# A product with zeros behind each pair of second score products in the decaying attention of a 12-sublayer decoder

## The chip, the cores and the metric

## The reference

The model is four layers of three sublayers each, numbered 0 to 11, on x of 4 x 512 x 256. The change is in sublayer 3, an attention with 16 heads of 16 whose keys and values come out of a latent of 64 and whose scores decay with distance:

```python
q = x @ W_q
k = x @ W_k
v = x @ W_v
latent_kv = (k + v) @ W_down_kv
k_rec = (latent_kv @ W_up_k)
v_rec = (latent_kv @ W_up_v)
...
scores = jnp.einsum('bhqd,bhkd->bhqk', qh, k_rec) / math.sqrt(d)
decay = jnp.exp(-LAMBDA_DECAY * jnp.abs(t[:, None] - t[None, :]))
scores = scores * decay[None, None, :, :]
attn = jax.nn.softmax(scores, axis=-1)
out = jnp.einsum('bhqk,bhkd->bhqd', attn, v_rec)
```

## The kernel before

All sublayers are written into one program, one instruction queue to an engine, with semaphores between them. `turned_attention` writes sublayers 3, 4, 6, 7 and 9; the flag `decay` is set for sublayer 3 alone. It computes the scores twice. First with queries on the partitions (`maxima_pair`, L351): VectorE reduces them to a maximum for each query (L574). Then turned, with keys on the partitions (`turned_pair`, L376): these second products go through the decay (VectorE, L585, `scale`), have the maxima subtracted by a product of 4 rows that adds onto the same banks (`subtract_maxima`, L395), and are exponentiated by ScalarE (`weights`, L503). `values` (L407) multiplies the exponentials with the values, eight executed products for two steps.

The work is a loop over sequences b (four, with a lead-in and a lead-out) and, in each, over 64 units i in steps of two; a step is a pair of heads at one block of 128 keys. So there are 32 steps to a sequence and 128 in sublayer 3. A pair takes two of eight PSUM banks; first and second products share six of them in turn, so a step waits for the banks of earlier ones. The order on TensorE is written out by hand and is the same in each step: the first products of a pair 12 steps ahead, the subtraction for the pair of the step before, the second products, `values` in every second step, and then a job.

Jobs (`job_pe`, places in the tables `NEXT`, `LAST` and `MAXIMA`) are the projections and transposes of the next and the last sequence, one to a step at most in most steps: L308 is the projection onto keys plus values, L311 the latent, L296 the queries, L301 the keys, L314 the values, L323 the transposed maxima, L334 the output projection.

`turned_pair` ends in an increment of `s_psum` on its last product. `scale` on VectorE waits for it, and TensorE's next `subtract_maxima` waits for `scale`. `e.zeros` is 128 x 256 of zeros in SBUF, `e.decay` 128 x 4 x 512 with the decay, both fp32; the operands of the score products are in the type fp32r.

Of the kernel before, what the change touches and what calls it, by code (L numbers as in the profile page):

```python
# [22 lines left out]
P = 128  # L23
B, S, D = 4, 512, 256
# [112 lines left out]
def turned_attention(nc, e, group, use, ws, cfgs, no):  # L137
# [8 lines left out]
    norms, n0, decay, latent = cfg["norms"], cfg["norm_base"], cfg["decay"], cfg["latent"]  # L146
# [88 lines left out]
    def slot(b, g):  # L235

        return ((use * B + b) * 2 + g // 2) % SLOTS, g % 2
# [13 lines left out]
    def turned_banks(b, i):  # L251
        return 2 * ((b * UNITS + i + 1) % 3)
# [14 lines left out]
    def moved(b, k):  # L267

        return a.m_moved.at(cfg["moved"] * B + b, k)
# [7 lines left out]
    def pe(pe):  # L277
# [85 lines left out]
        def turned_pair(b, i):  # L363
            g, c, j = i // 16, i % 16 // T, i % T
            at_slot, place_of_g = slot(b, g)
            if i % 16 == 0 and not decay:
                pe.wait_ge(*moved(b, 32 * (g + 1)))
            before = b * UNITS + i + LEAD
            if before <= NB * UNITS:
                pe.wait_ge(*a.n_used.at(use * B, before // 2))  # L370
            else:
                pe.wait_ge(*a.s_used.at(use * B, (before - LEAD) // 2 - 2))
            banks = [turned_banks(b, i) + s for s in range(2)]
            for s in range(2):
                r = slice(64 * s, 64 * (s + 1))
                last = nc.tensor.matmul(e.ps[:, banks[s], first(b, c):S], a.ks[r, at_slot, place_of_g, j // 2, c * P:(c + 1) * P],  # L376
                                        a.qs[r, at_slot, place_of_g, j // 2, first(b, c):S],
                                        start=True, stop=not causal(b))
            if not causal(b):
                last.then_inc(a.s_psum.sem, 1)  # L380
            if causal(b):
                for u in range(2):
                    for s in range(2):
                        r = slice(64 * s, 64 * (s + 1))
                        last = nc.tensor.matmul(e.ps[:, banks[s], c * P:(c + 1) * P], a.pick[r, u, :], a.sooner[r, u, :], start=False, stop=(u == 1))
                last.then_inc(a.s_psum.sem, 1)
# [24 lines left out]
        for b in range(-1, NB + 1):  # L411
            enter(pe, b)
            for i in range(0, UNITS, 2):
                if (b, i) == (-1, UNITS - LEAD):
                    pe.wait_ge(a.prepared, cfg["prepared"] + 2)
                    pe.wait_ge(a.rows_set, BIAS_LOADS + 6 * 16 * (no + 1))
                    if any_causal:
                        pe.wait_ge(a.masks_made, cfg["causals"] + 1)
                if unit := natural(b, i):
                    maxima_pair(*unit)  # L420
                if decay and (pair := pair_before(b, i)):
                    subtract_maxima(*pair)
                if 0 <= b < NB:
                    turned_pair(b, i)
                if chunk := chunk_at(b, i):
                    values(*chunk)
                for which in jobs_at(b, i):
                    job_pe(*which)
# [2509 lines left out]
```

## Time and profile before

| | |
|---|---|
| median of 3 runs | 4678.49 us (4673.41 to 4685.34) |
| the profiled execution | 4686.06 us, its span 4684.0 us |
| TensorE products | busy 3702.4 us, 16024 instructions |
| VectorE | busy 2615.4 us |
| ScalarE | busy 1808.2 us |
| GpSimd | busy 1066.0 us |
| mean granted clock of TensorE | 0.829 |

Busy times are sums over the whole program, whose stages have different limits; what bounds sublayer 3 is read from its own stretch. A row of the engines in order of time has the start, the time that the group took, the engine, the line, the operation, output and inputs, the shape, the count in the group, and in brackets an idle time and what ended it. PEld is TensorE's loading of weights.

### The profile page before, as it was taken

What the parts mean: (1) busy time and instruction counts of PE and PEld (TensorE: products, weight loads), DVE (VectorE), ACT (ScalarE), POOL (GpSimd) and SP (SyncE); (2) the same over time, 40 slices, a digit from 0 to 9 for tenths busy, and PEclk for the clock granted to TensorE, in tenths of its full rate; (3) what the DMA queues carried; (4) which work ended last, traced back from release to release, by engine and by line L of the source; (5) the groups of instructions that cost most, each with busy time, mean ns of one, the idle gap of its engine ahead of it and who ended that gap; (6) DMA issues with size and microseconds to landing.
All of it is one profiled execution on the core that took longest, in us unless ns stands there. A gap on an engine that the chain in (4) does not pass through costs nothing.

```text
span 4684.0 us, 48460 instructions
## 1 busy us (share of the span) xinstructions
PE 3702.4 (79%) x16024; PEld 1957.1 (42%) x16024; DVE 2615.4 (56%) x4522; ACT 1808.2 (39%) x2707; POOL 1066.0 (23%) x1075
## 2 busy tenths in 40 slices
PE   6888788888755899966786985898878957977775
PEld 3444444444422333322334653563336635642224
DVE  5868788695332667745653224546653224437775
ACT  5757587683211233323451212444541213432220
POOL 5656566562000000012210330000001320011111
PEclk9989988899855667667896996889987986988886
DMA  2000000001001311214323115333323134310000
GB/s 78 1 1 0 1 0 0 0 0 52 16 0 23 41 21 21 32 16 52 52 29 141 43 49 92 49 42 51 46 52 122 45 80 54 42 29 18 9 0 18
DMA packets 94404, 166.60 MB, mean 36 GB/s; under 512 B 13808, under 2 KB 49200, under 8 KB 93296
## 3 DMA queue, kind: packets, MB, share of 16 engines
q1 hardware_dynamic: 79904, 136.92, 15.8%
q0 software_dynamic: 7488, 20.46, 1.4%
q10 hardware_dynamic: 6800, 6.62, 1.1%
q8 instruction: 106, 1.74, 0.2%
q14 instruction: 106, 0.87, 0.1%
HBM read 77.11 MB, written 16.52 MB: 20 GB/s over the span
## 4 chain that ended last, share of the span: by engine, by line
PE 55%; DVE 18%; issue 10%; DMA 5%; DVEq 5%; ACT 3%; SPq 2%; POOL 1%; POOLq 1%; ACTq 1%
PE ps L1591 6%; PE ps L814 5%; PE ps L407 4%; PE ps L824 4%; PE ps L351 3%; PE ps L376 3%; PE ps L1609 3%; DVE turn_negm L578 2%; PE ps L334 2%; DMA turn_qs<-turn_mrow 2%; PE ps L296 2%; DVEq L954 1%; SPq L716 1%; DVEq L960 1%; PE ps L304 1%
## 5 line engine op out<-in xcount | busy, mean ns | idle before, releaser
L503 ACT ACTIVATE turn_pt<-ps 128x1024 f32<-128x1024 f32 (+3 forms) x640 | 567.5, 897 | 732.5 <-PE ps L395 234.8
L578 DVE TENSOR_REDUCE turn_negm<-ps 128x2 f32<-128x1024 f32 (+3 forms) x512 | 516.5, 1020 | 298.5 <-PE ps L360 167.1
L351 PE MATMUL ps<-turn_ks,turn_qs 64*128 64x512 f32 (+3 forms) x1280 | 336.4, 518 | 102.3 <-DMA turn_qs<-zeros 46.8
L376 PE MATMUL ps<-turn_qs,turn_ks 64*128 64x512 f32 (+3 forms) x1280 | 310.0, 483 | 100.7 <-DMA turn_qs<-turn_mrow 51.2
L407 PE MATMUL ps<-turn_pt,turn_vp 128*32 128x512 f32 (+3 forms) x2560 | 359.7, 639 | 4.7 <-ACT turn_pt L503 3.1
L93 POOL TENSOR_TENSOR vareps<-mv,epsilon 128x4 f32<-128x4 f32 x56 | 12.0, 214 | 1492.8 <-DVE mv L66 1491.6
L824 PE MATMUL ps<-dist_wt,dist_vp 128*128 128x512 f32 x512 | 274.4, 688 | 84.1 <-DVE ctx_seq L964 84.1
L1591 PE MATMUL ps<-mix_wgu,mix_xt 128*128 x624 | 297.7, 600 | 1.9 <-DVE mix_xt L1791 1.9
L351 PEld LDWEIGHTS ps<-turn_ks,turn_qs 64*128 64x128 f32 x1280 | 139.4, 212 | 376.7 <-issue 237.1
L814 PE MATMUL ps<-dist_qa,dist_ka 128*128 128x512 f32 x512 | 283.0, 686 | 15.4 <-DVE dist_x L941 14.7
L941 DVE TENSOR_SCALAR dist_x<-ps,dist_k 128x512 f32<-128x512 f32 x256 | 190.1, 750 | 96.6 <-PE ps L814 82.6
L376 PEld LDWEIGHTS ps<-turn_qs,turn_ks 64*128 64x128 f32 x1280 | 136.8, 211 | 220.7 <-DVE turn_negm L578 76.1
L574 DVE CUSTOM_DVE_ANT_0 ps<-ps,decay 128x512 f32<-128x512 f32 x256 | 171.3, 714 | 89.3 <-PE ps L351 88.6
L948 DVE RECIPROCAL dist_wt<-dist_x 128x512 f32<-128x512 f32 x64 | 214.2, 3348 | 2.5 <-PE ps L824 1.7
L824 PEld LDWEIGHTS ps<-dist_wt,dist_vp 128*128 128x128 f32 x512 | 109.6, 223 | 214.3 <-issue 212.5
L585 DVE TENSOR_TENSOR ps<-ps,decay 128x1024 f32<-128x1024 f32 x128 | 159.6, 1247 | 46.7 <-PE ps L376 46.7
L1017 POOL TENSOR_TENSOR dist_x<-dist_x,dist_wt 128x512 f32<-128x512 f32 x128 | 166.4, 1300 | 48.9 <-ACT dist_wt L890 40.6
L876 ACT ACTIVATE dist_x<-dist_x 128x512 f32<-128x512 f32 x256 | 144.5, 620 | 73.6 <-DVE dist_x L941 72.9
L1021 POOL TENSOR_TENSOR dist_wt<-dist_x,dist_wt 128x512 f32<-128x512 f32 x128 | 168.2, 1314 | 19.7 <-issue 1.3
L1804 DVE COPY mix_out<-ps 128x256 f32<-128x256 f32 x78 | 33.1, 425 | 242.6 <-PE ps L1609 242.6
L879 ACT ACTIVATE dist_x<-dist_x,eps 128x512 f32<-128x512 f32 x256 | 163.8, 710 | 4.4
L814 PEld LDWEIGHTS ps<-dist_qa,dist_ka 128*128 128x128 f32 x512 | 96.8, 210 | 149.5 <-DVE dist_x L941 100.6
(473 smaller groups left out, 6935.7 us busy)
## 6 DMA issues: line engine op xcount, KB each, us to landing
turn_qs<-ks SPq DMA_DIRECT2D x240, 128.0 KB
turn_ks<-turn_k_hi SPq DMA_DIRECT2D x160, 128.0 KB
mix_wgu<-in_gu SPq DMA_DIRECT2D x32, 512.0 KB, 10.4
turn_ks<-turn_k_lo SPq DMA_DIRECT2D x80, 128.0 KB
mix_wd<-in_d SPq DMA_DIRECT2D x16, 512.0 KB, 10.1
ctx_seq<-in_ctx_t SPq DMA_DIRECT2D x12, 512.0 KB, 3.8
weights_early<-in_w SPq DMA_DIRECT2D x1, 5772.0 KB, 20.5
weights_early<-in_w SPq DMA_DIRECT2D x1, 4354.0 KB, 13.7
```

Source lines behind the costliest of these rows:

```text
L351: last = nc.tensor.matmul(e.ps[:, banks[s], 0:width(b, t)], a.qs[r, at_slot, place_of_g, j // 2, t * P:(t + 1) * P], a.ks[r, at_slot, plac ...
L376: last = nc.tensor.matmul(e.ps[:, banks[s], first(b, c):S], a.ks[r, at_slot, place_of_g, j // 2, c * P:(c + 1) * P], a.qs[r, at_slot, plac ...
L407: last = nc.tensor.matmul(e.ps[BLK * j:BLK * (j + 1), VALUE, first(b, c):S], a.vp[:, b % 2, c, GROUP * g + j, :], a.pt[:, (b * CHUNKS + k) ...
L503: nc.scalar.activation(a.pt[:, (b * CHUNKS + k) % PT, j:j + 2, first(b, c):S], e.ps[:, banks:banks + 2, first(b, c):S], ACT.Exp, scale=cfg ...
L574: last = nc.vector.tensor_tensor_reduce(e.ps[:, banks + s, :], e.ps[:, banks + s, :], e.decay[:, t, :], 1.0, -3e38, ALU.mult, ALU.max, a.n ...
L578: nc.vector.tensor_reduce(a.negm[:, g % 2, t, j // 2:j // 2 + 3:2], e.ps[:, banks:banks + 2, 0:width(b, t)], AX, ALU.max, negate=True)\
L814: nc.tensor.matmul(e.ps[:, RING[i % 2], :], m.ka[:, h % 2, c * P:(c + 1) * P], m.qa[:, h % 2, :], start=True, stop=True).then_inc(m.d_psum ...
L824: nc.tensor.matmul(e.ps[:, NUM[h % 2], :], m.vp[:, h % VBUFS, c, :], m.wt[:, h % 3, c, :], start=(c == 0), stop=(c == C - 1)).then_inc(m.p ...
L941: nc.vector.tensor_scalar(m.x[:, h % 3, c, :], e.ps[:, RING[i % 2], :], m.k2[:, h % 2, c:c + 1], 0.0, ALU.add, ALU.max)\
L948: nc.vector.reciprocal(m.wt[:, h % 3, 0, :], m.x[:, h % 3, 0, :]).then_inc(m.w_dve.sem, 1)
L1021: nc.gpsimd.tensor_tensor(r, x, r, ALU.mult).then_inc(m.w_pool.sem, 1)
L1591: last = nc.tensor.matmul(e.ps[:, (GATE, UP)[h][j % 2], :], m.xt[:, j % 2, k, :], m.wgu[:, bass.ds(expert[j], 1), k, h * F:(h + 1) * F].re ...
```

## The change

`turned_pair` gets one product more where `decay` is set: 128 x 128 zeros as weights, the first 256 elements of the decay's first block as moving operand, added (`start=False`) onto the first 256 columns of the second bank of the pair. It stands behind the pair's two second products, and the increment of `s_psum` goes with the last product written, which is now this one.

```diff
                 last = nc.tensor.matmul(e.ps[:, banks[s], first(b, c):S], a.ks[r, at_slot, place_of_g, j // 2, c * P:(c + 1) * P],
                                         a.qs[r, at_slot, place_of_g, j // 2, first(b, c):S],
                                         start=True, stop=not causal(b))
+            if decay:
+                last = nc.tensor.matmul(e.ps[:, banks[1], 0:D], e.zeros[:, 0:P], e.decay[:, 0, 0:D], start=False, stop=True, skip_group_check=True)
             if not causal(b):
                 last.then_inc(a.s_psum.sem, 1)
```

The line numbers behind the change are two higher (L397 and L409 are before's L395 and L407). TensorE's queue in the middle of the second sequence, where output projections of the sequence before stand between the steps, before:

```order
L376 MATMUL ps<-turn_qs,turn_ks 128x512 x2
L334 MATMUL ps<-weights_odd,turn_ont 128x256 x4
L351 MATMUL ps<-turn_ks,turn_qs 128x512 x2
L395 MATMUL ps<-turn_mrow,turn_which 128x512 x2
L376 MATMUL ps<-turn_qs,turn_ks 128x512 x2
L407 MATMUL ps<-turn_pt,turn_vp 32x512 x4
L351 MATMUL ps<-turn_ks,turn_qs 128x512 x2
```

The same place of TensorE's queue after:

```order
L376 MATMUL ps<-turn_qs,turn_ks 128x512 x2
L380 MATMUL ps<-decay,zeros 128x256
L334 MATMUL ps<-weights_odd,turn_ont 128x256 x4
L351 MATMUL ps<-turn_ks,turn_qs 128x512 x2
L397 MATMUL ps<-turn_mrow,turn_which 128x512 x2
L376 MATMUL ps<-turn_qs,turn_ks 128x512 x2
L380 MATMUL ps<-decay,zeros 128x256
L409 MATMUL ps<-turn_pt,turn_vp 32x512 x4
L351 MATMUL ps<-turn_ks,turn_qs 128x512 x2
```

Each pair of second products has one new row behind it and nothing else has moved. At the end of sublayer 3, where no first products are left, TensorE's queue before is:

```order
L376 MATMUL ps<-turn_qs,turn_ks 128x512 x2
L407 MATMUL ps<-turn_pt,turn_vp 32x512 x4
L395 MATMUL ps<-turn_mrow,turn_which 128x512 x2
L407 MATMUL ps<-turn_pt,turn_vp 32x512 x4
L327 MATMUL ps<-consts,turn_ot 128x128 x16
```

And after, at the same place at the end of sublayer 3:

```order
L376 MATMUL ps<-turn_qs,turn_ks 128x512 x2
L380 MATMUL ps<-decay,zeros 128x256
L409 MATMUL ps<-turn_pt,turn_vp 32x512 x4
L397 MATMUL ps<-turn_mrow,turn_which 128x512 x2
L409 MATMUL ps<-turn_pt,turn_vp 32x512 x4
L327 MATMUL ps<-consts,turn_ot 128x128 x16
```

Here too the new row stands between the second products and `values`; 128 rows are added in all, and the other engines' queues are as they were.

## Rows read from the trace of the kernel before

**Rows 1.** Stretches: us, busy PE, PEld, DVE, ACT, POOL, granted clock, DMA, GB/s

```profile
1557.00:2062.00 505.00, 461.98 (x1570) 174.43 (x1566) 341.30 (x680) 168.05 (x190) 3.62 (x6) 0.70 0.16 20
1605.80:1654.60 48.80, 46.18 (x137) 15.48 (x136) 32.92 (x65) 16.43 (x19) 0.00 (x0) 0.59 0.33 46
1747.50:1784.40 36.90, 33.74 (x157) 14.19 (x156) 33.30 (x66) 16.63 (x20) 0.00 (x0) 1.00 0.42 55
```

**Rows 2.** Waits of 1557 to 2062 us: us in total, times, longest

```profile
ACT turn_pt L503 <- PE ps L395: 232.2, 126, 7.2
DVE ps L574 <- PE ps L351: 86.0, 43, 7.3
...
PEld ps L395 <- DVE ps L585: 50.7, 57, 1.9
DVE ps L585 <- PE ps L376: 46.7, 57, 2.7
```

**Rows 3.** Engines in order of time, a step at 2.4 GHz

```profile
1754.76 0.72 PE L395 MATMUL ps<-turn_mrow,turn_which 4*128 4x512 f32 x2
...
1755.40 0.50 PE L376 MATMUL ps<-turn_qs,turn_ks 64*128 64x512 f32 x2
...
1755.83 1.06 PE L407 MATMUL ps<-turn_pt,turn_vp 128*32 128x512 f32 x8
...
1755.95 1.23 DVE L585 TENSOR_TENSOR ps<-ps,decay 128x1024 f32<-128x1024 f32 x1
1756.83 0.19 PEld L351 LDWEIGHTS ps<-turn_ks,turn_qs 64*128 64x128 f32 x2 [0.84 <-ACT turn_pt L503]
...
1757.26 0.73 PE L395 MATMUL ps<-turn_mrow,turn_which 4*128 4x512 f32 x2
```

**Rows 4.** Engines in order of time, a step at 1.2 GHz

```profile
1704.96 0.29 PEld L351 LDWEIGHTS ps<-turn_ks,turn_qs 64*128 64x128 f32 x2 [0.33 <-issue]
...
1705.68 1.21 PE L395 MATMUL ps<-turn_mrow,turn_which 4*128 4x512 f32 x2
1705.79 0.70 DVE L574 CUSTOM_DVE_ANT_0 ps<-ps,decay 128x512 f32<-128x512 f32 x1 [0.54 <-PE ps L351]
...
1706.83 0.79 PE L376 MATMUL ps<-turn_qs,turn_ks 64*128 64x512 f32 x2
...
1707.55 1.93 PE L407 MATMUL ps<-turn_pt,turn_vp 128*32 128x512 f32 x8
```

**Rows 5.** TensorE in order of time: L334 and what follows, at 2.4 and at 1.2 GHz

```profile
1758.35 1.99 PE L334 MATMUL ps<-weights_odd,turn_ont 128*128 128x256 f32 x8
1760.27 0.51 PE L351 MATMUL ps<-turn_ks,turn_qs 64*128 64x512 f32 x2
...
1886.11 3.78 PE L334 MATMUL ps<-weights_odd,turn_ont 128*128 128x256 f32 x8
1889.82 0.79 PE L351 MATMUL ps<-turn_ks,turn_qs 64*128 64x512 f32 x2
```

**Rows 6.** Stretches, line L585 alone: us, busy (count), granted clock, DMA, GB/s

```profile
1605.80:1654.60 48.80, 14.98 (x13) 0.59 0.33 46
1747.50:1784.40 36.90, 14.94 (x12) 1.00 0.42 55
```

**Rows 7.** Stretches of TensorE: us, busy (count), granted clock, DMA, GB/s; then one row in order of time

```profile
1713.30:1720.10 6.80, 6.12 (x7) 0.50 0.00 0
1720.10:1727.00 6.90, 5.83 (x30) 0.99 0.00 0
1727.00:1733.80 6.80, 6.03 (x7) 0.50 0.00 0
1733.80:1785.00 51.20, 47.58 (x214) 1.00 0.32 41
1785.00:1798.70 13.70, 13.70 (x43) 0.50 0.75 82
...
1713.98 6.75 PE L308 MATMUL ps<-xnt,weights_odd 128*128 128x512 f32 x8 [1.61 <-DVE turn_on L553]
```

## The prediction

> **What bounds the kernel now.** I read the busy times of the stretch first, then who waited for whom in it, then the engines in order of time in one step at each clock, and last the granted clock of neighbouring stretches. Sublayer 3 runs its 128 steps between 1557 and 2062 us: 505 us in which TensorE is busy 462 us, VectorE 341 us, ScalarE 168 us, at a mean granted clock of 0.70 [rows 1]. The reader is to see two things in that row. TensorE is the engine with the least air, 43 us in 505. And 0.70 between the two levels 0.5 and 1.0 means that 40% of the stretch (202 us) ran at 2.4 GHz and 60% (303 us) at 1.2 GHz. The waits agree: ScalarE waits 232 us for the maxima products of L395, VectorE's reduction 86 us for the first products of L351 and its multiplication 47 us for the second products of L376, while TensorE's own longest wait for another engine is 51 us, for VectorE's multiplication [rows 2].
>
> Two steps show the mechanism. At 2.4 GHz [rows 3] a step is a ring: VectorE multiplies (L585, 1.23 us), then TensorE subtracts maxima (L395 from 1754.76), makes the second products (L376 from 1755.40), and VectorE's next multiplication begins at 1755.95, just behind them. From L395 to the next L395, at 1757.26, are 2.50 us. TensorE has little slack in it either: L376, L407, L351 and L395 stand there without a gap. At 1.2 GHz [rows 4] TensorE alone sets the pace: from L351 at 1704.96 through L395 and L376 to L407 at 1707.55 its rows touch, and VectorE waits for L351.
>
> **The change, part by part.** Nothing is removed or moved. 128 products are added, one a step, all between L376 and whatever stood behind it; the increment that lets VectorE multiply moves from L376 to the added product, so VectorE's multiplication waits for it too, and behind that multiplication stand L395 and ScalarE's exponentials.
>
> The price of one at either clock. The trace has no product with `zeros`, but L334 has the same shape: 128 rows, 128 columns, 256 moving elements, fp32. The program's order has four for a job (the order of before, above) where the trace has eight, so one written product is two executed ones. At 2.4 GHz the eight of L334 begin at 1758.35 and the next L351 at 1760.27: 1.92 us. At 1.2 GHz they begin at 1886.11 and L351 at 1889.82: 3.71 us [rows 5]. A quarter of each is the lower bound: 0.48 and 0.93 us. The upper bound adds one weight load that isn't hidden, L351's 0.19 at 2.4 GHz and 0.29 at 1.2 GHz [rows 3, 4]: 0.67 and 1.22 us. In the ring at 2.4 GHz, where VectorE is as slow as TensorE, the multiplication begins later by the added product's two passes, about 0.48 us; in steps where TensorE has a further job it is the whole slot. I take 0.55 us at 2.4 GHz, near the lower end, and 1.1 us at 1.2 GHz, where nothing else can cover it. Below nothing it can't go as a price: the instruction waits for nothing and everything behind it is later.
>
> A figure of the Trainium skill would make this cheaper: the page "TensorE: Matmul & The Clock Gate", section "Back-to-back issue gap", gives N/2.4 + 2.5 ns between products at 2.4 GHz, so 109 ns for 256 columns, measured with bf16. By it 128 products would add an estimated 14 us. The L334 rows, with fp32 operands as the added product has, are four times that, and I go by them.
>
> How many steps run at which clock. Two stretches of 12 steps each, at the same place of sublayer 3's first and second sequence: 48.8 us at a mean clock of 0.59 and 36.9 us at 1.00 [rows 1]; VectorE's multiplication stands 12 times in the second and 13 in the first, where both ends are counted [rows 6]. A step at 2.4 GHz is thus 3.08 us. The first stretch is 82% at 1.2 GHz, so a step wholly at 1.2 GHz is 3.08 + (11.9/12)/0.82 = 4.29 us, or 1.2 us more. The second stretch also holds 20 more products, those of the sequence before, so 1.2 is a lower bound; with those products counted in (about 4.5 us more in the first stretch) it would be 1.65. I take 1.3. The 303 us at 1.2 GHz hold 303/4.29 = 71 steps and the rest, 57, ran at 2.4 GHz.
>
> If the clock stays as it was, the sum is 57 x 0.55 + 71 x 1.1 = 31 + 78 = +109 us (with the bounds of the price, +93 to +125).
>
> What the product may do to the clock. Being full-height products, the added ones are of the kind that stands ahead of the rises. From 1713.3 to 1720.1 the clock was 0.50, and TensorE ran eight L308 products with all 128 rows one behind the other; then it rose to 1.00, and in the stretch behind, with 4-row L395, 64-row L351 and L376 and a wait, it fell back to 0.50 at 1727.0. After the next eight L308 it rose at 1733.8 and held for 51.2 us, in which the short steps alternated with L296 and L334 products [rows 7]. So full-height products back to back were what came ahead of rises, and thin products and waits ahead of falls. Busy time alone is not it: the 13.7 us from 1785.0 are 100% busy and at 0.50 throughout [rows 7].
>
> The Trainium skill, same page, section "What's actually happening", says that "the default state is throttled, and activity releases the throttle." Taken plainly it speaks for this change: more activity, a higher clock, and the rival "all at 2.4 GHz" below. The 13.7 us fully busy at 0.50 differ from the plain reading, and rows decide.
>
> Here the added product fills 0.43 us of a step at 2.4 GHz and 0.85 us at 1.2 GHz with all rows at work (the two slots less the weight load), against a step of 2.5 to 4.3 us, and every second step it stands right ahead of the eight L407. That helps rises in steps with L407 and helps a clock that is high to stay. It does not remove what precedes the falls: the L395 with 4 rows, and TensorE's waits for VectorE. In the last 12 steps there is no L351 at all, and few jobs. I take a third of the 71 slow steps, 24, to become fast. This is the chosen number, between none and all. They give back 24 x 1.3 = 31 us, and the prices become 81 x 0.55 + 47 x 1.1 = 45 + 52 = 97 us. **Sum: 97 - 31 = +66 us.** The profiled execution took 4686.06 us (4684.0 of it the span), 7.6 us above the median of the runs, 4678.49; +66 on that median is 4745 us (4752 as a profiled execution).
>
> Other edges cost nothing that I can find: no queue issues anything more, no DMA or semaphore is added, VectorE, ScalarE and GpSimd run the same instructions. The sublayers behind are shifted whole.
>
> **The rivals.**
> - *The clock does not follow* (the product does not do what it seems to be for, because zeros count for nothing, or because the falls go on as before and each longer slow step undoes a rise): +109 us, 4787 us. For it: clocks of 0.50 beside 100% busy [rows 7]. Against it: full-height products ahead of both rises. The trace has no product of zeros, so it can't say.
> - *All at 2.4 GHz*, the other side: 71 x 1.3 = 92 us come back and 128 x 0.55 = 70 us are paid: -22 us, 4656 us. The place is the fall behind a step, as at 1727.0; if the added product prevents each of them, the cover for the thin L395 is complete. Each step that becomes fast is worth 1.3 + 0.55 = 1.85 us, so it decides from 109 / 1.85 = 59 of the 71 steps on. For it: the 51.2 us that held with short steps and no added product [rows 7]. Against: it needs more than four fifths of the slow steps, the last 12 of which have no other dense work.
> - *A draw*: 52 to 66 steps become fast, within 14 us of the median. Nothing but the count separates it from the last one.
> - *The product hides in TensorE's air.* 43 us of idle time in the stretch [rows 1] could take at most that, so +66 would become about +25. Against: the product ends ahead of the multiplication that TensorE then waits for, so the idle time moves with it.
>
> **How the numbers follow.** The forecast with a third of the steps, and its neighbours from a tenth to two thirds (+96 to +22), 0.58. The clock doesn't follow, 0.20. Draw 0.11. All or nearly all fast, 0.11. A measurement of this kernel tells about 0.3%, 14 us, from no change: faster 0.11, same 0.12 (the draw and a sliver of the forecast's lower end), slower 0.77. The range that holds 8 in 10 is 4668 to 4792 us: above, it takes in the unchanged clock with a little of its price's bound (+93 to +125); below, it ends at -10, within the draw, and leaves out the full gain. The slower cases' own range is 4693 to 4792.
>
> **What would show it.** Right: the granted clock of sublayer 3 between 0.75 and 0.85; 256 more executed products with 128 rows and 256 elements, beginning about 0.43 us behind L376 at 2.4 GHz and 0.72 us at 1.2 GHz; a step like that of [rows 3] at about 3.0 us, one like that of [rows 4] longer by 1.0 to 1.2 us; VectorE's wait for the added product larger than its 47 us for L376; sublayers before and after as long as before. Wrong: a clock at 0.95 or above in the stretch (then faster), or at 0.70 or below (then near 4787); a slot of the added product well under 0.48 us; or a step at 2.4 GHz that stays at 2.5 us, which would mean that the ring had slack I didn't see.

## The result: 0.75% slower, at a higher clock

| | before | after |
|---|---|---|
| median | 4681.91 us | 4713.99 us |
| ratio, 95% interval | | 1.0075 [1.0049, 1.0100] |
| profiled execution | 4686.06 us | 4711.31 us |
| 128 steps, first multiplication to last | 501.8 us | 536.1 us |
| granted clock in them | 0.70 | 0.80 |
| steps more than half at 2.4 / at 1.2 GHz | 48 / 79 | 81 / 46 |

The last line counts the 127 intervals from one VectorE multiplication to the next by the granted clock in each. The forecast was slower by 66 us; it is slower by 32 us in the medians (0.69%) and by 34 us in the stretch itself. The profiled execution as a whole is longer by 25 us only: sublayers 6 and 7 took some 3 us less and sublayer 9 some 5 us less in this one execution, though nothing in them was changed.

The same stretches after, with the columns of [rows 1] (us, busy PE, PEld, DVE, ACT, POOL, granted clock, DMA, GB/s), the whole sublayer first and then the two pieces of 12 steps:

```profile
1559.70:2095.80 536.10, 502.10 (x1816) 205.29 (x1820) 344.53 (x678) 168.09 (x190) 3.62 (x6) 0.80 0.15 19
1610.80:1663.20 52.40, 49.67 (x161) 18.63 (x162) 32.88 (x64) 16.10 (x18) 0.00 (x0) 0.71 0.31 40
1755.20:1796.80 41.60, 40.55 (x181) 18.19 (x182) 34.33 (x66) 16.68 (x19) 0.00 (x0) 1.00 0.39 51
```

TensorE's idle time fell from 43 to 34 us. The third row is the clean one: wholly at 2.4 GHz before and after, 36.9 us became 41.6, so 12 steps paid 4.7 us, 0.39 us each. In the second, the clock rose from 0.59 to 0.71 and the time still grew, from 48.8 to 52.4 us.

The waits of the stretch after, which answer to [rows 2] (us in total, times, longest):

```profile
ACT turn_pt L505 <- PE ps L397: 238.4, 127, 8.0
DVE ps L587 <- PE ps L380: 102.6, 100, 3.7
DVE ps L576 <- PE ps L351: 65.6, 51, 5.9
...
PEld ps L397 <- DVE ps L587: 52.1, 70, 2.0
```

VectorE's multiplication (L587 now) waited 47 us for the second products; it waits 103 us for the added product, which is last ahead of it. The wait for the first products fell from 86 to 66 us; it goes with the clock of the steps, 46 us at 0.94 and 96 us at 0.63 in two of the runs below.

The step of [rows 3] after (start, us, engine, line, operation, output and inputs, shape, count):

```profile
1763.35 0.73 PE L397 MATMUL ps<-turn_mrow,turn_which 4*128 4x512 f32 x2 [0.46 <-DVE ps L587]
...
1764.01 0.51 PE L376 MATMUL ps<-turn_qs,turn_ks 64*128 64x512 f32 x2
...
1764.45 0.70 PE L380 MATMUL ps<-decay,zeros 128*128 128x256 f32 x2
...
1765.08 1.07 PE L409 MATMUL ps<-turn_pt,turn_vp 128*32 128x512 f32 x8
1765.18 1.23 DVE L587 TENSOR_TENSOR ps<-ps,decay 128x1024 f32<-128x1024 f32 x1 [0.58 <-PE ps L380]
...
1766.50 0.73 PE L397 MATMUL ps<-turn_mrow,turn_which 4*128 4x512 f32 x2
```

And one at 1.2 GHz, as [rows 4]:

```profile
1704.83 1.22 PE L397 MATMUL ps<-turn_mrow,turn_which 4*128 4x512 f32 x2
1705.98 0.79 PE L376 MATMUL ps<-turn_qs,turn_ks 64*128 64x512 f32 x2
1706.70 1.22 PE L380 MATMUL ps<-decay,zeros 128*128 128x256 f32 x2
1707.85 1.94 PE L409 MATMUL ps<-turn_pt,turn_vp 128*32 128x512 f32 x8
1707.96 1.23 DVE L587 TENSOR_TENSOR ps<-ps,decay 128x1024 f32<-128x1024 f32 x1 [1.60 <-PE ps L380]
```

The slot of the product is read from its start to the next start: 0.63 us (1764.45 to 1765.08) and 1.15 us (1706.70 to 1707.85). It begins 0.44 and 0.72 us behind L376, where L407 began before.

The clock is seen in stretches of TensorE (us, busy and count, granted clock, DMA, GB/s). From the last L308 of the second sequence on it held longer, where before it fell at 1785 [rows 7], and it still fell behind:

```profile
1738.60:1810.30 71.70, 69.98 (x303) 1.00 0.37 45
1820.50:1858.00 37.50, 36.81 (x104) 0.50 0.00 0
```

The first piece is 72 us at 2.4 GHz where before there were 51. The second lies around the beginning of the third sequence: 98% busy, with the added product in every step, and at 1.2 GHz for 37 us.

### The profile page after: what moved, and what is told of

The parts are those of the page before. It is cut to its first block, busy times and chain, and to the rows that moved or that the text cites. A ratio compares the mean times of both kernels' runs of the same rounds, so it can differ in the third digit from the quotient of the medians.

```text
span 4709.2 us, 48972 instructions
## 1 busy us (share of the span) xinstructions
PE 3733.5 (79%) x16280; PEld 1982.2 (42%) x16280; DVE 2619.9 (56%) x4522; ACT 1808.1 (38%) x2707; POOL 1066.0 (23%) x1075
## 4 chain that ended last, share of the span: by engine, by line
PE 55%; DVE 17%; issue 11%; DVEq 5%; DMA 4%; ACT 3%; SPq 2%; POOL 1%; POOLq 1%; ACTq 1%
PE ps L1593 6%; PE ps L816 4%; PE ps L409 4%; PE ps L826 3%; PE ps L351 3%; PE ps L1611 3%; PE ps L376 3%; DVE turn_negm L580 2%; PE ps L334 2%; DVEq L956 2%; SPq L718 2%; PE ps L296 2%; DMA turn_qs<-turn_mrow 1%; DVEq L962 1%; PE ps L304 1%
## 5 line engine op out<-in xcount | busy, mean ns | idle before, releaser
L376 PE MATMUL ps<-turn_qs,turn_ks 64*128 64x512 f32 (+3 forms) x1280 | 299.4, 467 | 99.9 <-DMA turn_qs<-turn_mrow 54.4
L409 PE MATMUL ps<-turn_pt,turn_vp 128*32 128x512 f32 (+3 forms) x2560 | 342.1, 610 | 5.5 <-ACT turn_pt L505 3.1
L376 PEld LDWEIGHTS ps<-turn_qs,turn_ks 64*128 64x128 f32 x1280 | 132.6, 204 | 213.2 <-DVE turn_negm L580 76.2
L587 DVE TENSOR_TENSOR ps<-ps,decay 128x1024 f32<-128x1024 f32 x128 | 158.2, 1236 | 103.3 <-PE ps L380 102.6
```

What stands on the lines that cost most here:

```text
L409: last = nc.tensor.matmul(e.ps[BLK * j:BLK * (j + 1), VALUE, first(b, c):S], a.vp[:, b % 2, c, GROUP * g + j, :], a.pt[:, (b * CHUNKS + k) ...
```

## The experiments

Three causes were open: the slot of the product, its effect on the clock, and the place where it delays the multiplication. Each run below is compared with the kernel before as it was timed beside that run; the clock and the duration named are those of the 128 steps.

**The same product with 4 rows.** It keeps the columns, the place and the wait, and takes away the rows:

```diff
-                last = nc.tensor.matmul(e.ps[:, banks[1], 0:D], e.zeros[:, 0:P], e.decay[:, 0, 0:D], start=False, stop=True, skip_group_check=True)
+                last = nc.tensor.matmul(e.ps[:, banks[1], 0:D], e.zeros[0:GROUP, 0:P], e.decay[0:GROUP, 0, 0:D], start=False, stop=True, skip_group_check=True)
```

> The added product keeps its columns and its place but has 4 rows of zeros instead of 128. Theory (the slot is paid in every step, 0.63 us at 2.4 GHz and 1.13 us at 1.2 GHz, and part of it comes back because full-height products raise the clock): the same slot without the return, so the granted clock of sublayer 3's steps stays near 0.70 (after: 0.80) and the time is 70 to 120 us above before. Rival (any product that fills TensorE's queue raises the clock): as the changed kernel, +25 to +40 us, clock 0.80. Rival (the clock gave nothing back, the slot is simply cheaper than thought): also +25 to +40 us, but at a clock of 0.70.

Measured: 4828.2 us, ratio 1.0310 [1.0294, 1.0326], +148 us.

```profile
1558.40:2204.60 646.20, 617.85 (x1816) 243.17 (x1820) 346.19 (x677) 168.13 (x190) 3.62 (x6) 0.63 0.13 16
```

TensorE is busy 618 of 646 us and the clock is lower than before the change, 0.63 against 0.70. Both rivals fall: a busy queue doesn't raise the clock, and the 128-row product did give something back, since without its rows the same queue is 114 us slower than the changed kernel. The theory expected 0.70 and 70 to 120 us; the loss went beyond, because the clock fell. By the count of the table above 32 steps are left at 2.4 GHz and 95 at 1.2 GHz. The steps that stayed wholly at one clock grew by 0.45 and 1.16 us in the mean, so 32 x 0.45 + 95 x 1.16 = 125 us are slots, and 16 more slow steps at 1.27 us (measured below) are 20 us: 145 us against 144 us in the stretch. Why the clock fell no run takes apart.

**The product at twice the columns.**

```diff
-                last = nc.tensor.matmul(e.ps[:, banks[1], 0:D], e.zeros[:, 0:P], e.decay[:, 0, 0:D], start=False, stop=True, skip_group_check=True)
+                last = nc.tensor.matmul(e.ps[:, banks[1], 0:S], e.zeros[:, 0:P], e.decay[:, 0, 0:S], start=False, stop=True, skip_group_check=True)
```

> The added product is 512 columns instead of 256. Theory: the slot grows to about 1.06 us at 2.4 GHz and 2.0 us at 1.2 GHz, the clock of the steps rises to 0.90 or more; with nearly all steps at 2.4 GHz that is 128 x 1.06 = 136 us paid and 70 to 90 us given back, +45 to +80 us over before. Rival (the slot is mostly hidden, the clock decides): not slower than the changed kernel, +0 to +32 us.

Measured: 4716.55 us, ratio 1.0077 [1.0061, 1.0093], +36 us.

```profile
1554.80:2089.30 534.50, 496.38 (x1816) 183.56 (x1820) 344.26 (x677) 168.31 (x190) 3.63 (x6) 0.93 0.16 19
```

The clock rose to 0.93, as expected, and the time is that of the changed kernel: 67 steps more than before are mostly at 2.4 GHz, where the change has 33 more, but each step pays more, and the two nearly cancel. Compared step by step, the 36 steps wholly at 2.4 GHz here and before grew by 0.78 us in the mean, less than the 1.06 us expected, so the result lies below the theory's 45 to 80 us. The rival's upper bound, 32 us, is missed by 4 us only, so this run alone doesn't tell the two apart; that a step grows by 0.78 us does.

**The product in half of the steps**, first in those without `values`, then in those with it:

```diff
-            if decay:
+            if decay and i % 4 == 0:
```

> The added product stands only in the steps without a product with the values, 64 instead of 128. Theory: half the slots, 64 x 0.63 to 1.13 us = 40 to 72 us, and less of the clock, near 0.75: +5 to +30 us over before. Rival (all of the clock comes from covering the steps that have no dense product): clock 0.80 at half the price, -15 to +5 us.

Measured: 4717.0 us, ratio 1.0074 [1.0051, 1.0096], +37 us. The steps took 544.2 us at 0.70:

```profile
1562.00:2106.20 544.20, 504.62 (x1688) 201.54 (x1692) 342.12 (x678) 167.75 (x190) 3.62 (x6) 0.70 0.15 19
```

Both expectations missed. The mean clock did not move, and 64 products cost 42 us in the stretch, 0.66 us each, with little given back: by the count of steps 8 more are mostly at 2.4 GHz.

```diff
-            if decay:
+            if decay and i % 4 == 2:
```

> The counterpart of the run with the product in every second step: here it stands only in the steps that also have the eight products with the values, right ahead of them, 64 instead of 128. Theory (each is paid as a slot, and one beside dense products raises the clock more easily than one in a thin step): a clock of 0.72 to 0.80 in the steps, 0 to 25 us above before. Rival (64 do not change the clock, wherever they stand): 0.70 and +30 to +45 us, as with the other half.

Measured: 4706.95 us, ratio 1.0063 [1.0041, 1.0085].

```profile
1559.30:2088.90 529.60, 493.79 (x1690) 190.47 (x1692) 341.64 (x679) 168.05 (x190) 3.62 (x6) 0.74 0.15 20
```

The clock is in the theory's range and above the other half's. The time is in the rival's by the medians (+34 us) and between the two ranges by the stretch (+28 us). Beside dense products it returns a little more, but by the medians the two halves are each as slow as the whole; why the return sets in so late is not settled by these runs.

**Full height without a product more.** The subtraction of the maxima is a product of 4 rows in every step. Here it has 128, of which 124 are zeros in both operands; nothing is added, and its columns stay:

```diff
-                last = nc.tensor.matmul(e.ps[:, turned_banks(b, i) + s, :], a.which[:, 2 * s + u, :], a.mrow[0:GROUP, g % 2, :],
+                last = nc.tensor.matmul(e.ps[:, turned_banks(b, i) + s, :], a.which[0:P, 2 * s + u, :], a.mrow[0:P, g % 2, :],
...
+        if decay:
+            nc.gpsimd.memset(a.which[:].bitcast(F32), 0.0)
+            nc.gpsimd.memset(a.mrow[:].bitcast(F32), 0.0)
...
-            a.which = sb("turn_which", [GROUP, GROUP, P], FR, scope=scope)
+            a.which = sb("turn_which", [P, GROUP, P], FR, scope=scope)
```

> No added product; the subtraction of the maxima, which was a product of 4 rows, gets all 128 rows, of which 124 are zeros on both sides. The number of products and columns stays that of before. Theory (rows at work raise the clock, and their price is only the slot): the clock without a slot, 0.85 or more in the steps, and 40 to 90 us below before. Rival (busy time raises the clock, whatever the rows): no change, within 14 us of before, clock 0.70. Rival (loading 128-row weights costs more than 4-row ones): 256 products at up to 0.2 us more, up to +50 us.

Measured: 4588.6 us, ratio 0.9805 [0.9791, 0.9820], 92 us faster than before, just beyond the 40 to 90 expected, and 125 us faster than the changed kernel. Both rivals fall.

```profile
1555.10:1973.10 418.00, 360.96 (x1562) 141.95 (x1564) 334.63 (x680) 167.31 (x190) 3.62 (x6) 0.94 0.20 25
```

The number of TensorE's products in the stretch is before's, 1562 (the same stretch of before, 1557.4 to 2059.3, has 1562); only the clock differs, 0.94, and 84 us went. At the same clock the steps are as long as before: the 36 that lie wholly at 2.4 GHz in both differ by 0.00 us in the mean. The weight load of the 4-row product before, and a step of this run in order of time:

```profile
1757.26 0.29 PEld L395 LDWEIGHTS ps<-turn_mrow,turn_which 4*128 4x128 f32 x2 [0.24 <-DVE ps L585]
...
1707.54 0.30 PEld L395 LDWEIGHTS ps<-turn_mrow,turn_which 128*128 128x128 f32 x2 [0.78 <-DVE ps L585]
1707.54 0.73 PE L395 MATMUL ps<-turn_mrow,turn_which 128*128 128x512 f32 x2 [0.46 <-DVE ps L585]
1708.21 0.50 PE L376 MATMUL ps<-turn_qs,turn_ks 64*128 64x512 f32 x2
...
1710.04 0.73 PE L395 MATMUL ps<-turn_mrow,turn_which 128*128 128x512 f32 x2
```

The weights of 128 rows load in the 0.30 us that those of 4 rows took (0.29 us, the first row), the product takes 0.73 us as before, and the ring has its 2.50 us of before, 1707.54 to 1710.04. By the same count 13 steps are left at 1.2 GHz, 66 fewer than before: 84/66 = 1.27 us for each.

**Half of that height.** 64 rows instead of 128 in both operands:

```diff
-                last = nc.tensor.matmul(e.ps[:, turned_banks(b, i) + s, :], a.which[0:P, 2 * s + u, :], a.mrow[0:P, g % 2, :],
+                last = nc.tensor.matmul(e.ps[:, turned_banks(b, i) + s, :], a.which[0:64, 2 * s + u, :], a.mrow[0:64, g % 2, :],
```

> As the run with the 128-row subtraction, but with 64 rows, 60 of them zeros; no added product. Theory (the rows at work raise the clock): between before and the 128-row one, a clock of 0.75 to 0.90 in the steps and 15 to 70 us below before. Rival (the gain of the 128-row one came from something else in it, as another weight load or the cleared tiles): either all of its 92 us or none.

Measured: 4602.65 us, ratio 0.9822 [0.9805, 0.9839].

```profile
1560.60:1985.40 424.80, 360.60 (x1562) 157.02 (x1564) 333.31 (x680) 166.87 (x190) 3.62 (x6) 0.84 0.19 24
```

The clock stands between, 0.84, as the theory has it. The time is at 79 us below before, a little beyond the 15 to 70 expected, and its interval overlaps that of 128 rows. The clock does not explain all of it: by the count of steps 34 are left at 1.2 GHz, 45 fewer than before, which at 1.27 us is 57 of the 77 us that the stretch lost. The steps also became shorter at the same clock, by 0.16 us in the mean of the 36 wholly at 2.4 GHz in both and by 0.35 us in the 11 wholly at 1.2 GHz, which with 128 rows they did not. The rows show where:

```profile
1708.27 0.39 PE L395 MATMUL ps<-turn_mrow,turn_which 64*128 64x512 f32 x1
...
1708.27 0.39 PE L376 MATMUL ps<-turn_qs,turn_ks 64*128 64x512 f32 x1
...
1709.05 1.07 PE L407 MATMUL ps<-turn_pt,turn_vp 128*32 128x512 f32 x8
```

A subtraction of 64 rows and a second product of 64 rows start together, and from the first L395 to L407 are 0.78 us, where [rows 3] has 1.07 us (1754.76 to 1755.83). So this run is evidence for the clock by its clock and not by its time.

**Both together:** the 128-row subtraction, and with it the added product:

```diff
+            if decay:
+                last = nc.tensor.matmul(e.ps[:, banks[1], 0:D], e.zeros[:, 0:P], e.decay[:, 0, 0:D], start=False, stop=True, skip_group_check=True)
```

> The 128-row subtraction together with the added product of the changed kernel. Nearly all steps then run at 2.4 GHz with and without the added product, so the difference to the 128-row one alone is the price of the product there. Theory: 0.55 us (0.45 to 0.63) in each of 128 steps, 58 to 80 us above the 128-row one, 10 to 35 us below before. Rival (the price at 2.4 GHz is mostly hidden): within 25 us of the 128-row one, 65 us or more below before.

Measured: 4641.42 us, ratio 0.9901 [0.9883, 0.9919], 53 us above the 128-row subtraction alone and 40 us below before, each some 5 us outside the theory's range.

```profile
1558.40:2020.40 462.00, 421.51 (x1816) 180.14 (x1820) 343.31 (x678) 168.19 (x190) 3.63 (x6) 0.98 0.18 22
```

With the clock at 0.94 and 0.98, this is nearly pure price: 53/128 = 0.41 us a step in the medians, 44/128 = 0.34 us in the stretches. In the 101 steps that lie wholly at 2.4 GHz in both, the mean is 0.43 and the median 0.59 us. The rival (mostly hidden) falls, and the theory's 0.55 for every step was too high.

**The product ahead of the subtraction.** It goes onto the bank that the second products then overwrite, where TensorE may be waiting for the multiplication, and the multiplication waits for L376 again:

```diff
+                if decay and 0 <= b < NB:
+                    added(b, i)
                 if decay and (pair := pair_before(b, i)):
                     subtract_maxima(*pair)
...
+        def added(b, i):
...
+            nc.tensor.matmul(e.ps[:, turned_banks(b, i) + 1, 0:D], e.zeros[:, 0:P], e.decay[:, 0, 0:D], start=True, stop=True, skip_group_check=True)
```

> The same product with zeros, but ahead of the subtraction, where TensorE may be waiting for the multiplication, written onto the bank that the second products then overwrite; the multiplication no longer waits for it directly. Theory (a slot of TensorE is paid unless TensorE waits there): at 1.2 GHz the same price, at 2.4 GHz less in the steps that wait, so 5 to 30 us faster than the changed kernel: 0 to 27 us above before. Rival (the price is that the multiplication waits for the product): most of the price is gone and the clock is as in the changed kernel, 20 us or more below before. Rival (place is without effect): +32 us as the changed kernel.

Measured: 4694.01 us, ratio 1.0025 [1.0010, 1.0040], 13 us above before and some 20 us below the changed kernel.

```profile
1558.70:2082.80 524.10, 503.04 (x1816) 0.80 0.16 20
```

(Here busy TensorE alone is shown, then clock, DMA, GB/s.) The clock is the changed kernel's, 0.80, and TensorE's idle time is 21 us, 13 less than there. The theory's range holds (0 to 27 us above before) and both rivals fall. The place is worth 12 us in the stretch, in the slowest of this kernel's 12 executions, and some 20 us in the medians. Of the price of about 80 us that is worked out below, that is a quarter at most: the rest stays, as a slot on TensorE.

## Why the prediction came out as it did, step by step

**Slower, by the price exceeding the return: shown.** The 4-row product shows that the price is there without the return; the 128-row subtraction shows that the return is there without the price.

**The price at 1.2 GHz, 1.1 us: right.** The slot is 1.15 us, and the 18 steps that ran wholly at 1.2 GHz before and after grew by 1.07 us in the mean, 1.15 in the median.

**The price at 2.4 GHz, 0.55 us in each of 81 steps: the step of the prediction that failed.** The slot is 0.63 us, near the upper bound of 0.67 that counts one weight load not hidden. But not every step pays it: the 35 steps wholly at 2.4 GHz in both grew by 0.38 us in the mean, 0.51 in the median, and 0.41 us a step is what the medians of the pair of 128-row kernels give. The steps are of two kinds. In 24 of the 35, VectorE's multiplication waits for the added product, and they grew by 0.57 us in the mean; in the other 11 it does not wait, and they grew by nothing (-0.02 us). The prediction's 81 x 0.55 = 45 us measures as 81 x 0.38 = 31 us. In the pair of 128-row kernels it is 0.55 us in 78 steps and 0.03 us in 23. The prediction had the whole slot in steps where TensorE has a job; what decides is whether VectorE has enough work of a job to do before it multiplies, as it has in all of these 11 and 23 steps and in this one of the changed kernel:

```profile
1747.62 1.23 DVE L587 TENSOR_TENSOR ps<-ps,decay 128x1024 f32<-128x1024 f32 x1 [0.30 <-PE ps L380]
...
1750.05 0.75 DVE L540 SCALAR_TENSOR_TENSOR ks<-ps,zeros,ks 128x512 fp32r<-128x512 f32 x1 [1.21 <-ACT ks L480]
...
1750.74 0.70 PE L380 MATMUL ps<-decay,zeros 128*128 128x256 f32 x2
...
1751.97 1.27 DVE L587 TENSOR_TENSOR ps<-ps,decay 128x1024 f32<-128x1024 f32 x1
```

TensorE has its job too here (L296), and still nothing is paid. The product begins at 1750.74 and is done before VectorE, busy with a job's L540 and the two reductions, comes to its multiplication at 1751.97. From multiplication to multiplication are 4.35 us; the same step before took 4.38. (The 0.43 and 0.85 us that the prediction names as the part of a step with all rows at work are not its slots less the weight load: its upper bounds less that load are 0.48 and 0.93. Nothing in its sum uses them.)

**The ring at 2.4 GHz: right in kind, short in size.** About 3.0 us was expected for the step of [rows 3]; L397 to L397 is 3.15 us in the rows above (1763.35 to 1766.50), where it was 2.50. The multiplication begins 1.17 us behind L376 (1764.01 to 1765.18) instead of 0.55, so it is later by the whole slot and not by the 0.48 us of two passes.

**How many steps become fast: 24 of 71 expected.** By the trace's count 33 more are mostly at 2.4 GHz, and the total after, 81 and 46, is what the prediction's own sum had, 81 and 47. That is luck: its starting point, 57 and 71, was off by nine and eight (48 and 79), and its third of the slow steps, a chosen number, was nine too low. The clock came out in the range named, 0.80 in 0.75 to 0.85.

**What a step gives back: 1.3 us, right.** The 128-row subtraction measured 1.27 us for each of 66 steps.

The sum with the measured terms: 81 x 0.38 + 46 x 1.07 = 80 us of price, 33 x 1.27 = 42 us of return, +38 us, against +34 us measured in the stretch. The prediction had 97 and 31. Both terms erred to the slow side, the price by 17 us and the return by 11, so the forecast was about twice what came.

**The rivals.** "The clock does not follow" is refuted by 0.80 against 0.70: products of zeros do count. "All at 2.4 GHz" did not come: the first and the last steps, a piece of the first sequence and the turns from one sequence to the next stayed at 1.2 GHz. Its balance has the right sign, though: with both changes, at a clock of 0.98, the kernel is 40 us below before, and the product still costs 44 to 53 us against the same kernel without it. "A draw" needed 52 steps or more to become fast, and 33 did. "Hidden in TensorE's air" is true in part, and the prediction dismissed it too quickly: idle time fell by 9 us from before to after, and by 16 us, 57 to 41, between the two 128-row kernels, whose clocks are nearly the same. That is about what the free steps at 2.4 GHz save, but far from the 43 us that it took as its most.

**Activity and the clock.** TensorE was 96% busy at a clock of 0.63 with the 4-row product, and 86% busy at 0.94 with the 128-row subtraction. The Trainium skill's page "TensorE: Matmul & The Clock Gate", section "What's actually happening", has it that "activity releases the throttle"; by these rows that can't mean busy time here.

## What to carry to other kernels

Where a stretch runs at 1.2 GHz although TensorE is busy, look for products with few rows before adding products: giving an existing thin product its full height with zeros took 92 us off here, and adding a product of full height cost 32. Price an added product by the start-to-start distance of a row of the same shape and operand type at either clock, the weight load of the next product included, and then ask in which steps another engine is later anyway: those paid nothing here. A rise of the clock is no gain by itself: the changed kernel and the one with twice the columns stand at 0.80 and 0.93 and at the same time.

## What was not expected of the hardware

- Rows of zeros raise the clock: 124 of them added to a product of 4 rows, and nothing else in the steps, took it from 0.70 to 0.94.
- A product of 4 rows and one of 128 take the same time at the same clock, 0.73 us for the two of 512 columns at 2.4 GHz, and their weights load alike, 0.29 and 0.30 us.
- Subtractions of 64 rows ran beside the second products, which have 64 rows too, and those of 4 rows did not: the two together took 0.78 and 1.07 us at 2.4 GHz.
- Adding thin work lowered the clock, 0.70 to 0.63, with TensorE 96% busy.
